# Routing in rounds of eight batches, and gated expert rows added straight into the output

## The edit

Routing is done for eight batches at a time: each batch only copies its logits into a table of eight (`keep_logits`), and once in eight batches VectorE, TensorE and ScalarE do `choose`, `positions`, `gate_odds`, `count`, `gate` and `place` for 16 tiles of 128 tokens (the last eight batches in rounds of 4, 2, 1 and 1). Loops of the tower cover eight batches instead of two (four on GpSimd). The gate is worked out in the same round and scattered with the token number, as a pair, into the slot table. Empty slots point at 2048 spare rows behind the tokens, zeroed at the start, both in `x2_dram` and in the output, which has 2048 rows more (cut off on the host).

The tower stores `h2` into the output itself. In the expert stage VectorE multiplies each row by its gate while it copies it from PSUM, and GpSimd adds the rows into the output with an indirect DMA that accumulates. It issues add and gather in turn, the gather for the group after next, and waits for each add to land. The stores of `eo` and the whole combine stage are gone, as is the work on all tokens in `finish_routes`.

```diff
-LOOP_FIRST = 4
+LOOP_FIRST = 12
+PERIOD = 8
+PAD = 2048
...
     # tower, before the batches (SyncE)
+                for pad in pads:
+                    for k in range(PAD * dm // (P * 1024)):
+                        sp.dma_start(pad[:, k * 1024:k * 1024 + 1024], zero_f).then_inc(s_zd, 16)
+                sp.wait_ge(s_c0, 6)
                 for c in range(2):
-                    sp.dma_start(slot_dram[c].rearrange("(p m) o -> p (m o)", p=P), zero_i[:, :]).then_inc(s_zd, 16)
+                    sp.dma_start(slot_dram[c].rearrange("(p m) o -> p (m o)", p=P), empty_i[:, :, :].rearrange("p m o -> p (m o)").bitcast(U32)).then_inc(s_zd, 16)
...
     # tower, VectorE
-                def choose(n):
+                def keep_logits(n):
+                    t = 2 * (n.c % PERIOD)
+                    if t == 0:
+                        need(dve, s["below_ready"], block_of(n, nb).before(2))
                     need(dve, s["lg_full"], n.before(1, 1))
...
+                    dve.tensor_copy(lg8[:, t:t + 2, :].rearrange("p t e -> p (t e)"), t_ps[:, 0:2 * ne]).then_inc(s["lg_kept"], 1)
+
+                def choose(q, last):
...
+                    for c, src in enumerate((lg, rs_)):
+                        best, place_of = top[:, t0:t0 + nt, c], rank[:, t0:t0 + nt, c]
+                        dve.tensor_reduce(best, src, AX, ALU.max).then_inc(s["chosen"], 1)
+                        need(dve, s["chosen"], q.before(STEPS, 6 * c + 1))
+                        dve.tensor_tensor(cd, src, spread(best), ALU.is_equal).then_inc(s["chosen"], 1)
+                        need(dve, s["chosen"], q.before(STEPS, 6 * c + 2))
+                        dve.tensor_tensor(cd, cd, ranks, ALU.mult).then_inc(s["chosen"], 1)
...
-                    on(D, -2, choose)
+                    if choice:
+                        choose(choice, i + -3)
+                    on(D, -2, keep_logits)
                     on(M, 0, magnitudes, 2)
-                    on(D, -2, count)
+                    if counted:
+                        count(counted)
                     on(A, 3, ekv_tile, 1)
                     on(M, 0, magnitudes, 3)
                     maxima(0, 1)
-                    on(D, -2, place)
+                    if counted:
+                        gate(counted, counted_last(i, nb), spent)
+                        place(counted)
                     on(B, 2, part_high)
                     maxima(2, 3)
...
     # experts, GpSimd
-                def body(q, split):
-                    if not q.last:
-                        gather(q)
+                def add_row(q, j):
+
+                    pool.indirect_dma_start(out=out, out_offset=bass.IndirectOffsetOnAxis(ap=out_id[q.b][:, j:j + 1], axis=0),
+                                            in_=eo[q.b][:, j, :], in_offset=None, compute_op=ALU.add).then_inc(out_added, 16)
+
+                def row_added(q, j):
+
+                    need_alone(pool, passed["pool"], out_added, q.number(64, 16 * j + 16))
+
+                def body(q, split, more=True):
                     if split:
...
                         split_low(1 - q.par, bass.ds(q.piece, 1))
+                    locate_out(q)
+                    if more:
+                        locate_rows(q, 2)
+                        need_alone(pool, passed["pool"], xtr_full, q.past(xtr_full, 2))
+                    need_alone(pool, passed["pool"], eo_ready, q.past(eo_ready, 2))
+                    for j in range(4):
+                        add_row(q, j)
+                        if more:
+                            gather_row(q, 2, j)
+                        row_added(q, j)
+                    pool.sem_inc(eo_free, 1)
...
     # experts, VectorE
-                        dve.tensor_copy(eo[q.b][:, 2 * half:2 * half + 2, :], o_ps[:, 2 * half:2 * half + 2, :]).then_inc(eo_ready, 1)
+                        weight = gates[:, bass.ds(q.number(4, 2 * half), 2)].rearrange("p (j a) -> p j a", a=1).broadcast_to((P, 2, 256))
+                        dve.tensor_tensor(eo[q.b][:, 2 * half:2 * half + 2, :], o_ps[:, 2 * half:2 * half + 2, :], weight, ALU.mult)\
+                            .then_inc(eo_ready, 1)
...
-def combine(nc, g):
```

More of the change, by code:

```diff
@@ L33 @@
 VW = 32
-LOOP_FIRST = 4
+LOOP_FIRST = 12
+PERIOD = 8
+STEPS = 11
+GATED = 9
+PAD = 2048
 class Batch:
@@ L46, in before @@
     def before(self, per=1, k=0):
-        return self.c * per + k if self.reg is None else self.reg * (2 * per) + (self.c * per + k)
+        return self.c * per + k if self.reg is None else self.reg * (PERIOD * per) + (self.c * per + k)
     def landed(self, per=16):
         rounds = self.c // 2 + 1
-        return rounds * per if self.reg is None else self.reg * per + rounds * per
+        return rounds * per if self.reg is None else self.reg * (PERIOD // 2 * per) + rounds * per
     @property
@@ L73, in need_alone, with __init__, before, chosen_in @@
         eng.sem_inc(passed, 1)
+class Block:
+    def __init__(self, c, reg, first, count):
+        self.c, self.reg, self.first, self.count = c, reg, first, count
+    def before(self, per=1, k=0):
+        return self.c * per + k if self.reg is None else self.reg * per + (self.c * per + k)
+def chosen_in(i, nb):
+    if i.reg is not None or 10 <= i.c < nb - 4:
+        return Block((i.c - 10) // PERIOD, i.reg, 0, PERIOD) if i.c % PERIOD == 2 else None
+    last = {nb - 2: (0, 0, 4), nb: (1, 4, 2), nb + 1: (2, 6, 1), nb + 2: (3, 7, 1)}
+    if i.c in last:
+        k, first, count = last[i.c]
+        return Block(nb // PERIOD - 1 + k, None, first, count)
+    return None
+def placed_in(i, nb):
+    if i.reg is not None or 10 <= i.c < nb - 4:
+        return chosen_in(i + -1, nb) if i.c % PERIOD == 3 else None
+    return chosen_in(i, nb)
+def scattered_in(i, nb):
+    if i.reg is not None or i.c < nb - 4:
+        return [i + -11] if has(i + -11, nb) else []
+    first = nb - 15 + 2 * (i.c - (nb - 4))
+    return [Batch(n) for n in range(first, min(first + 2, nb))]
+def block_of(n, nb):
+    if n.reg is not None or n.c < nb - PERIOD:
+        return Block(n.c // PERIOD, n.reg, 0, PERIOD)
+    k = n.c - (nb - PERIOD)
+    return Block(nb // PERIOD - 1 + (0, 0, 0, 0, 1, 1, 2, 3)[k], None, 0, 0)
+def counted_last(i, nb):
+    return i + -3 if chosen_in(i, nb) else i + -4
+def placed_over(i, nb):
+    q = placed_in(i, nb)
+    if q is None or (q.reg is None and q.c == 0):
+        return []
+    n = counted_last(i, nb) + -PERIOD
+    return [n, n + -1] if q.count > 1 else [n]
 def turns(eng, nb, step, ahead=3):
-    last_full = nb - 1 - ahead
-    trips = (last_full - LOOP_FIRST + 1) // 2
+    trips = (nb - ahead - LOOP_FIRST) // PERIOD
     for i in range(-3, LOOP_FIRST):
@@ L83, in turns @@
     with eng.Fori(0, trips) as j:
-        for c in range(2):
+        for c in range(PERIOD):
             step(Batch(LOOP_FIRST + c, j), nb)
-    for i in range(LOOP_FIRST + 2 * trips, nb + 2):
+    for i in range(LOOP_FIRST + PERIOD * trips, nb + 4):
         step(Batch(i), nb)
[L90 to L113, removed]
 def slot(h):
@@ L184, in tower @@
     qk_dram, slot_dram = g["qk_dram"], g["slot_dram"]
[L185 to L188, removed]
+    ident, filled = g["ident"], g["filled"]
+    tokens = g["tokens"]
+    h2_out_rows = g["out"][0:tokens, :].rearrange("(n lt p) d -> n p lt d", p=P, lt=2)
+    x2_dram = g["x2_dram"][0:tokens, :].rearrange("(n lt p) d -> n p lt d", p=P, lt=2)
+    pads = [d[tokens:tokens + PAD, :].rearrange("(p a) d -> p (a d)", p=P) for d in (g["out"], g["x2_dram"])]
     ctx = ExitStack()
@@ L278, in tower @@
         x2_t = sb("x2_t", [P, 2, 256])
[L280 to L292, removed]
+        nt = 2 * PERIOD
+        lg8 = sb("lg8", [P, nt, ne])
+        top = sb("top", [P, nt, 2])
+        cand = sb("cand", [P, nt, ne])
+        rest = sb("rest", [P, nt, ne])
+        rank = sb("rank", [P, nt, 2])
+        hot = sb("hot", [P, nt, 2, ne], BF16)
+        below = sb("below", [P, nt, ne + 1])
+        odds = sb("odds", [P, nt, ne + 1])
+        gz = {k: sb(f"gate_{k}", [P, nt]) for k in ("z", "rz", "g2", "sum", "den", "rd")}
+        locb = sb("locb", [P, nt, 2, ne])
+        loc = sb("loc", [P, nt, 2])
+        over = sb("over", [P, nt, 2])
+        flat = sb("flat", [P, nt, 2])
+        flat2 = sb("flat2", [P, nt, 2])
+        slot_u = sb("slot_u", [P, nt, 2], U32)
+        payload = sb("payload", [P, nt, 2, 2], U32)
         raw_ps = bank("raw_ps", [P, 2, 2, 256])
@@ L364, in _ @@
                     dve.tensor_copy(xid[0:64, h, :], ident[0:64, 0:64]).then_inc(s_d, 1)
-                dve.tensor_copy(iota_e[:, :], iota_i[:, :]).then_inc(s_d, 1)
+                dve.tensor_scalar(rank_e[:, :], iota_i[:, :], -1.0, float(ne), ALU.mult, ALU.add).then_inc(s_d, 1)
                 dve.wait_ge(s_w, 16 * (12 + 5 + len(rows)))
@@ L540, in x1_transposed, with project @@
                     transposed(n, x1, a_ps, "x1t_full")
-                def project(n, c):
+                def project(n, c, counted=None):
```

(216 more changed lines are left out.)

274 lines of the change are left out of this document (49 added, 225 removed).

## The computation

```python
def ffn(x, wg, w_gate, w_down):           # x = layernorm(h), T = 16384 tokens, C = 4096 slots per expert
    logits = tokens @ wg
    gates = softmax(logits)
    idx1 = argmax(gates);  idx2 = argmax(logits without idx1)
    g1, g2 = gates[idx1], gates[idx2];  g1, g2 = g1 / (g1 + g2), g2 / (g1 + g2)
    loc1 = cumsum(mask1) - mask1          # place of the token among those of its expert
    loc2 = cumsum(mask2) - mask2 + sum(mask1)
    keep1, keep2 = loc1 < C, loc2 < C
    disp[idx * C + loc] += tokens * keep  # for both choices
    eo = gelu(disp @ w_gate) @ w_down     # per expert
    return g1 * keep1 * eo[f1] + g2 * keep2 * eo[f2]
h = h + ffn(layernorm(h), ...)
```

## Baseline

| what | before |
|---|---|
| median of 3 runs | 5903.79 us (5896.9 to 5905.69) |
| profiled execution: its time, its span | 5910.38 us, 5908.3 us |
| busy: TensorE, VectorE, ScalarE, GpSimd | 79%, 63%, 50%, 48% |
| mean granted clock of TensorE | 0.879 |
| first matmul of the expert stage (transposes) | at 4052.8 us |
| GpSimd's indirect transfers: scatter, gather of rows, gather of results | 256 each |
| DMA rate in the last three of 40 slices | 120, 177 and 169 GB/s |

### One profiled run, no edit

How to read it: one execution, slowest core, us unless ns; L and a number is a source line. 1 busy time by engine, 2 the same in 40 slices (tenths; PEclk the granted TensorE clock), 3 DMA queues, 4 the chain that set the end, 5 groups by cost and what they waited for, 6 DMA issues and landing times. The chain is left out here.

```text
span 5908.3 us, 105034 instructions
## 1 busy us (share of the span) xinstructions
PE 4646.6 (79%) x32960; PEld 3471.8 (59%) x32960; DVE 3699.0 (63%) x7861; ACT 2979.7 (50%) x4753; POOL 2808.1 (48%) x2506
## 2 busy tenths in 40 slices
PE   5888788888888888888888878865999999999300
PEld 4555555555555555555555555535999999999300
DVE  3677667677676767676676767754555555555322
ACT  1766666666666676666666666661222222222000
POOL 2555555555555555555555555542222222222466
PEclk7988888888888989898888889877999999999655
DMA  2221222212122222212122221212111111111466
GB/s 59 50 59 44 57 52 51 57 45 61 46 54 55 51 58 51 58 47 59 46 55 53 51 58 47 58 28 77 59 52 54 62 58 63 44 49 46 120 177 169
DMA packets 199035, 360.04 MB, mean 61 GB/s; under 512 B 36324, under 2 KB 156518, under 8 KB 185446
## 3 DMA queue, kind: packets, MB, share of 16 engines
q1 hardware_dynamic: 165990, 290.14, 18.2%
q0 software_dynamic: 32768, 67.29, 4.6%
HBM read 220.87 MB, written 135.00 MB: 60 GB/s over the span
## 5 line engine op out<-in xcount | busy, mean ns | idle before, releaser
L956 DVE TENSOR_REDUCE rmax<-b_ps 128x2 f32<-128x512 f32 x1024 | 701.5, 685 | 460.6 <-PE b_ps L575 455.7
L1185 POOL TENSOR_TENSOR zb<-z_sb,b 128x512 f32<-128x512 f32 x512 | 533.5, 1042 | 792.2 <-DVE z_sb L981 790.4
L1572 ACT ACTIVATE h_f<-h_ps 128x512 f32<-128x512 f32 x512 | 305.3, 599 | 962.6 <-PE h_ps L1540 946.7
L981 DVE TENSOR_SCALAR z_sb<-raw_ps 128x1024 int32<-128x1024 int32 x512 | 623.2, 1217 | 264.9 <-PE raw_ps L595 194.7
L814 ACT ACTIVATE p_sb<-sh_ps 128x1024 f32<-128x1024 f32 x512 | 522.6, 1021 | 407.1 <-PE sh_ps L595 404.0
L1189 POOL TENSOR_TENSOR u_sb<-zb,z_sb 128x512 f32<-128x512 f32 x512 | 650.8, 1271 | 128.8 <-POOL zb L1185 120.2
L575 PE MATMUL b_ps<-k_stack,q_stack 96*128 96x256 bf16 x2048 | 405.3, 280 | 242.9 <-DVE rmax L956 199.6
L1552 PE MATMUL o_ps<-w_hi,ht_hi 128*128 128x256 f32 x2048 | 571.1, 279 | 0.0
L1552 PE MATMUL o_ps<-w_hi,ht_lo 128*128 128x256 f32 x2048 | 565.7, 276 | 0.0
L1552 PE MATMUL o_ps<-w_lo,ht_hi 128*128 128x256 f32 x2048 | 565.5, 276 | 0.0
L834 ACT ACTIVATE g_sb<-u_sb 128x1024 f32<-128x1024 f32 x512 | 541.2, 1057 | 16.2
(11 more groups left out here) (186 smaller groups left out, 10925.4 us busy)
## 6 DMA issues: line engine op xcount, KB each, us to landing
qk_dram<-qkp SPq DMA_DIRECT2D x384, 128.0 KB
eo_dram<-eo SPq DMA_DIRECT2D x64, 512.0 KB, 2.6
q_stack<-qk_dram SPq DMA_DIRECT2D x64, 384.0 KB
k_stack<-qk_dram SPq DMA_DIRECT2D x64, 384.0 KB
xb<-in_x SPq DMA_DIRECT2D x64, 256.0 KB, 18.7
q_stack<-qk_dram SPq DMA_DIRECT2D x64, 256.0 KB
k_stack<-qk_dram SPq DMA_DIRECT2D x64, 256.0 KB
h_dram<-h SPq DMA_DIRECT2D x64, 256.0 KB, 2.2
```

The source lines that it names most:

```text
L956: dve.tensor_reduce(rmax[:, slot(h), :], b_ps[:, :].rearrange("p (l m) -> p l m", l=2), AX, ALU.max)\
L981: dve.tensor_scalar(z_sb[b][:, :, :].rearrange("p j n -> p (j n)").bitcast(I32), raw_ps[:, :, :, :].rearrange("p j m n -> p (j m n)").bitc ...
L1185: pool.tensor_tensor(zb[:, :], z_sb[b][:, 1, :], b8[:, h:h + 1].broadcast_to((P, 512)), ALU.add)\
```

## Forecast, written ahead of the run

In the expert stage TensorE was taken as busy without a gap, then stalled by GpSimd's late gathers. Combine -372, stalls +385, clock +20, tower routing -165, zeroing +25 sum to -107 us: 5795 us, between 5600 and 6000.

## Timing with the edit

The changed kernel takes 6259.56 us (median of four runs, 6255.39 to 6261.9) against 5904.74 us: a ratio of 1.06, 95% interval 1.0581 to 1.0618. It is slower by 355 us.

A forecast was written before the change was run, and what follows sets the result against it.

The forecast's parts named there:

- The way to a slower kernel that was named: Expert stage: add lands in 5.2 us, cycle 5.5 us, stall 663 us in all, kernel about 6075 us; chance of slower 0.25.
- 4 us a cycle: Expert stage, GpSimd: each add, gather and wait takes 4 us, from 3.7 us landing and 0.3 us wait.
- 16.3 us: Expert stage: last gather lands at 3 x 4 + 1.3 + 3.0 us, against 10.1 us of room; TensorE stalls 6.2 us a group.
- The landing of an add: Expert stage: estimated at 3.7 us, a gather's 3.0 us with a read of the destination added.
- Its dip after the stalls: Expert stage: the clock dips after TensorE's stalls, adding some 20 us.
- routing in rounds: Tower: one round per eight batches saves 22 us in each of 7.5 rounds, -165 us.
- zeroing: Before the tower: zeroing 4.7 MB more costs +25 us at 177 GB/s.
- 388 us off the end: End of the kernel: the combine stage goes, taking away 388 us, or 372 us net of its replacement.
- 16 us for the last adds: End of the kernel: the last group's four scatter-adds replace the combine work at the end, about 16 us.

## Afterwards

### Why the prediction was wrong

The prediction was 5795 us, faster; the kernel takes 6259.56 us. The mechanism was named (TensorE waits in each group for rows that GpSimd fetches late), but the price of that wait was mis-sized so far that the sign of the sum changed. The way to a slower kernel that was named, an add that lands in 5.2 us and a stall of 10.7 us a group, came near in the stall (10.4 us) but not in its reason: the add lands in 3.8 us.

**The main cause.** In the expert stage GpSimd fetches the rows of a later group in turn with the scatter-adds of the present one, and waits for each add to land. The last gather therefore stands behind three landings, lands 19.8 us after the results were copied out, and TensorE, which is done with its other work 10.3 us after that copy (10.1 us in the kernel before), waits 9.6 us in the one group followed through the trace, 10.4 us in the mean of 63. With the same adds, gathers and waits, but two gathers behind each of the first two adds, the kernel took 5671.68 us: 588 us less, and 223 us less than the kernel before. So order alone decides between faster and slower.

**The step that failed: "4 us a cycle" and "16.3 us" to the last landing.** The forecast gave 4 us to each cycle of add, gather and wait, let the last gather land 16.3 us after the copy, and so put the stall at 6.2 us a group, 385 us in all; measured are 19.8 us, 10.4 us and 653 us. The landing of an add was guessed well (3.7 us; it took 3.8 to 4.0 us). What was left out stands around it. After the copy 0.85 us pass to the first add. After each landing 0.8 us pass to the next issue, where 0.3 us were put in, so a round is 4.7 us. (Only the last group, which stands outside the loops and gathers nothing, comes near that: there 0.27 to 0.45 us pass after a landing.) An add is issued in 1.6 us or more, not in a gather's 0.95 us, so the gather behind it leaves 1.9 us after the add starts, not 1.3. In sum 0.85 + 14.2 + 1.9 + 2.8 = 19.8 us. The trace of the kernel before already held a row like it: from the copy of a row number to the gather that waits for it, 0.81 us.

**The clock was mis-sized too.** Its dip after the stalls was given 20 us in all. The granted clock in one group of the kernel after (stretch, length, TensorE busy, clock, DMA share, GB/s):

```profile
5015.00:5024.00 9.00, 9.00 (x40) 1.00 0.31 44
5024.00:5034.00 10.00, 0.88 (x4) 0.66 0.37 66
5034.00:5037.00 3.00, 2.48 (x12) 0.50 0.00 0
5037.00:5040.00 3.00, 3.00 (x26) 0.94 0.00 0
5040.00:5043.00 3.00, 3.00 (x28) 1.00 0.00 0
```

It fell during the stall and stood at the lower level, 1.2 GHz, for the 3 us after it. Transposes take 1.96 instead of 1.03 us, and transposes and o phase together 13.8 instead of 11.9 us: 1.9 us a group, some 120 us in all. With the gathers in pairs, and waits of at most 1.9 us, the mean clock of 500 us of the stage was 0.99.

Together a group takes 35.1 us in the mean (first adds at 4026.7 and 6239.22 us, 63 groups apart) instead of 22.76 us: 63 x 12.3 = 779 us, where 405 us were forecast for stalls and clock. That is 374 us of the 465 us by which the forecast missed.

**The tower gave less.** Forecast were -165 us for routing in rounds and +25 us for zeroing, -140 in all; measured -60 us. Between the first and the last product of the mixer's keys and values (28.2 to 3777.2 us before, 39.5 to 3692.4 us after) the change saves 96 us, 1.5 us a batch and not the 2.6 us of TensorE's waits for the routing, let alone more. Most of those waits did go, but TensorE then met others. From 1000 to 1500 us in the kernel after:

```profile
PE t_ps L593 <- ACT qkf L852: 16.3, 8, 2.1
PE a_ps L529 <- DVE ekv L958: 10.9, 7, 1.8
```

Before, these two were 0.5 us and not among the rows at all; the waits for the routing were 21.1 us before and are 5.5 us after. From 100 to 3600 us they fell from 137.9 to 37.8 us, but all waits of TensorE together were 657.6 us before and 678.5 us after. The start costs 11 us, not 25. The end of the tower, which was not in the sum, is 24 us longer (from that last product to the first transposes of the experts 300.0 instead of 275.6 us), with the last eight batches routed in four rounds. That the new waits are what ate the gain was read from the two traces, not tried by a run. Nor is the -60 us firm: with the same tower and only GpSimd's part of the expert stage altered, the experts' first transposes start at 4004.8 us (gathers in pairs), 4001.8 us (all gathers ahead) and 4024.4 us (plain write) instead of 3992.4 us, which makes the tower's gain 28 to 60 us.

**The combine stage was right.** The forecast took 388 us off the end and put 16 us for the last adds in their place. 388 us went, and from the last group's `eo` to the end 22 us came, which are part of the expert stage's time after.

**Accumulation.** With a plain write in place of the add, which leaves the residual out, the kernel took 6004.45 us: the add's price against a write is 255 us of this kernel, or some 290 us by the expert stage alone (2267.8 against 1978.3 us), and TensorE's wait for the gathered rows fell with it, from 10.4 to 5.9 us a group in the mean. Even so that kernel was 110 us slower than the one before, measured beside it. The Trainium skill, DMA: Bandwidth & Descriptors, Rules for kernel authors, says that an accumulating transfer reads its destination and writes it later with nothing holding the bytes in between, so that another access of the same bytes must wait for its semaphore. No run here took the waits for the adds away, so whether all four are needed stays open. The same page, Anatomy of one DMA (SWDGE, gpsimd path), fits a transfer as 2.0 us and its bytes over 436e3 a microsecond, 2.3 us as an estimate for 128 KB; the plain write's 2.42 us agrees, the add's 3.8 us is not in it.

### What to carry to other kernels

When an engine issues both the loads for later work and the stores of the present one, and waits for the stores, count how many landings stand ahead of the last load, and compare that with the time until somebody needs it; a load that could have been issued long ago must not queue behind a wait for results. Here it paid to put the loads into the waits of the first stores (5671.68 us), rather than one into each (6259.56 us) or all before them (5758.73 us). And price a wait as landing plus the step from landing to the next issue, for every round.

### What the runs showed of the hardware

GpSimd's indirect transfer of 128 rows of 1 KB takes 1.6 us in the median (up to 2.1) to issue and 3.8 us (3.7 to 4.3) from the start of the issue to landing with accumulation in the changed kernel, against 1.2 us (1.0 to 1.3) and 2.6 us (2.4 to 2.7) as a plain write. From the landing of an add to the next issue on GpSimd 0.8 us pass in the loops of the changed kernel, and the same with all gathers ahead and with plain writes; in the last group, outside the loops, 0.27 to 0.45 us. What makes the difference was not tried. A gather issued right behind an add is not held up by it: it landed after 2.8 us in the changed kernel (3.0 us in the kernel before, where no add stands ahead of it).
